# Weights as the stationary operand in both matmuls of the first feed-forward

### Which function is being tuned?

```python
xn = _layernorm(x)                                  # 2048 tokens x 128
vals, idx = jax.lax.top_k((xn @ Wr.T).T, 64)        # per expert, 48 experts
w = jax.nn.softmax(vals, axis=-1)
xg = xn[idx]                                        # 48 x 64 x 128
h = gelu(jnp.einsum('ecd,esdm->ecsm', xg, W1) + b1[:, None])   # s = 4, m = 128
y = jnp.einsum('ecsm,esmk->ecsk', h, W2) + b2[:, None]         # k = 32
y = y.reshape(E, cap, D) * w[..., None]
out = jnp.zeros_like(xn).at[idx.reshape(-1)].add(y.reshape(-1, D))
```

### What does the change do?

In the first matmul W1 is now stationary, in eight pieces of 128x128, and 64 token columns move past each, so the hidden values come out transposed and the four transposes go. b1 is added as a column straight from that bank, and Gelu runs in place over two buffers in turn. In the second matmul W2 is stationary (128x32, eight pieces, 64 columns moving); its result is transposed too, so b2 is added as a column by a new VectorE operation, and a new transposition (`back`) turns the rows for the weighting. Weighted rows go back into the gathered rows' own buffer. Sixteen gathers are issued before the first scatter instead of six, the other eight before every second scatter, and the indices are turned into columns one attention tile earlier. Left out of the diff below: the load and transposition of b2 ahead of the stage, the removal of the pair indicator, and semaphore names and counts.

```diff
-    SLOT_STEP = 12
+    SLOT_STEP = 11
+    AHEAD0 = 16
...
-        pairind = sb("pairind", [2, P])
-        b2p = mem1[0:2, S:S + NP * D].rearrange("p (n d) -> p n d", d=D)
+        b2_in = sb("b2_in", [E0, D])
+        b2T = sb("b2T", [P, E0])
+        yT = sb("yT", [P, 2, P])
         xg = mem1[:, 5 * S:5 * S + NP * D].rearrange("p (n d) -> p n d", d=D)
         xgT = sb("xgT", [P, 2, P])
         hb = sb("hb", [P, 2, 512])
         hg = sb("hg", [P, 2, 512])
-        y_sb = sb("y_sb", [P, 4, D])
+        xs_in = sb("xs_in", [P, 4, D])
...
+        def h_bank(p):
+            return pS[:, p % 2, 0:512]
+        def yT_bank(p):
+            return pS[:, p % 2, 512:512 + P]
+        def h_out(p):
+            return (hg, hb)[p // 2 % 2][:, p % 2, :]
...
-            for p in range(6):
+            for p in range(AHEAD0):
                 gather(p)
             pool.wait_ge(sm["s_accz"], 16 * NACC)
             for p in range(NP):
-                if p + 6 < NP:
-                    gather(p + 6)
+                if p % 2 and AHEAD0 + p // 2 < NP:
+                    gather(AHEAD0 + p // 2)
                 pool.wait_ge(sm["s_ysc"], p + 1)
                 if p >= 2:
                     pool.wait_ge(s_sc[p % 2], 16 * (p // 2))
                 pool.indirect_dma_start(out=acc_rows,
                                         out_offset=bass.IndirectOffsetOnAxis(ap=s_idx[:, p:p + 1], axis=0),
-                                        in_=y_sb[:, p % 4, :], in_offset=None,
+                                        in_=xg[:, p, :], in_offset=None,
                                         compute_op=ALU.add).then_inc(s_sc[p % 2], 16)
...
-                    pe.wait_ge(sm["s_hr"], p - 1)
-                for e in range(2):
-                    last = nc.tensor.matmul(pS[64 * e:64 * e + 64, p % 2, 0:512], xgT[:, p % 2, 64 * e:64 * e + 64],
-                                            w1r[:, p % RING, NS * e:NS * e + NS, :], start=True, stop=True)
+                    pe.wait_ge(sm["s_hbias"], p - 1)
+                for n in range(2 * NS):
+                    e = n // NS
+                    last = nc.tensor.matmul(h_bank(p)[:, 64 * n:64 * n + 64], w1r[:, p % RING, n, :],
+                                            xgT[:, p % 2, 64 * e:64 * e + 64], start=True, stop=True)
                 last.then_inc(sm["s_h"], 1)
-            def turn_h(p):
-                pe.wait_ge(sm["s_hr"], p + 1)
-                if p >= 2:
-                    pe.wait_ge(sm["s_hbias"], p - 1)
-                for s in range(NS):
-                    last = nc.tensor.transpose(pS[:, p % 2, 512 + P * s:512 + P * s + P], hb[:, p % 2, P * s:P * s + P], ident[:, :])
-                last.then_inc(sm["s_ht"], 1)
 
             def down(p):
                 pe.wait_ge(sm["s_gelu"], p + 1)
                 if p == 0:
-                    pe.wait_ge(sm["s_b2load"], 16)
                     pe.wait_ge(sm["s_w2load"], 64)
                     pe.wait_ge(sm["s_cc"], 4)
                     pe.wait_ge(sm["s_fin"], NT)
                 if p >= 2:
-                    pe.wait_ge(sm["s_ysc"], p - 1)
-                yb = (pM, pH)[p % 2]
-                nc.tensor.matmul(yb[:, 0:D], pairind[:, :], b2p[:, p, :], start=True, stop=False,
-                                 skip_group_check=True)
+                    pe.wait_ge(sm["s_yt"], p - 1)
                 for n in range(2 * NS):
                     e, s = n // NS, n % NS
-                    last = nc.tensor.matmul(yb[64 * e:64 * e + 64, KY * s:KY * s + KY],
-                                            hg[:, p % 2, 64 * n:64 * n + 64], w2s[:, (2 * p + e) * NS + s, :],
-                                            start=False, stop=(n == 2 * NS - 1), skip_group_check=True)
-                last.then_inc(sm["s_y"], 1)
+                    last = nc.tensor.matmul(yT_bank(p)[KY * s:KY * s + KY, 64 * e:64 * e + 64],
+                                            w2s[:, (2 * p + e) * NS + s, :], h_out(p)[:, 64 * n:64 * n + 64],
+                                            start=True, stop=True)
+                last.then_inc(sm["s_yd"], 1)
+            def back(p):
+                pe.wait_ge(sm["s_yt"], p + 1)
+                if p >= 2:
+                    pe.wait_ge(sm["s_ysc"], p - 1)
+                nc.tensor.transpose((pM, pH)[p % 2][:, 0:D], yT[:, p % 2, :], ident[:, :]).then_inc(sm["s_y"], 1)
 
             spread(0)
             for p in range(NP):
                 up(p)
                 if p + 1 < NP:
                     spread(p + 1)
-                if p:
-                    turn_h(p - 1)
                 if p >= 2:
                     down(p - 2)
-            turn_h(NP - 1)
+                if p >= 3:
+                    back(p - 3)
             down(NP - 2)
+            back(NP - 3)
             down(NP - 1)
+            back(NP - 2)
+            back(NP - 1)
...
+            def bias_y(p):
+                dve.wait_ge(sm["s_yd"], p + 1)
+                if p >= 2:
+                    dve.wait_ge(sm["s_y"], p - 1)
+                nc.vector.tensor_tensor(yT[:, p % 2, :].rearrange("p (e c) -> p e c", e=2),
+                                        yT_bank(p).rearrange("p (e c) -> p e c", e=2),
+                                        b2T[:, 2 * p:2 * p + 2].unsqueeze(2).to_broadcast([P, 2, 64]),
+                                        ALU.add).then_inc(sm["s_yt"], 1)
             def scale_y(p):
                 dve.wait_ge(sm["s_y"], p + 1)
-                if p >= 4:
-                    dve.wait_ge(s_sc[p % 2], 16 * (p // 2 - 1))
-                nc.vector.tensor_scalar(y_sb[:, p % 4, :], (pM, pH)[p % 2][:, 0:D], w_col[:, p:p + 1], None,
+                nc.vector.tensor_scalar(xg[:, p, :], (pM, pH)[p % 2][:, 0:D], w_col[:, p:p + 1], None,
                                         ALU.mult).then_inc(sm["s_ysc"], 1)
 
             lift(0)
             def bias_h(p):
-                dve.wait_ge(sm["s_ht"], p + 1)
-                if p >= 2:
-                    dve.wait_ge(sm["s_y"], p - 1)
-                nc.vector.tensor_tensor(hg[:, p % 2, :].rearrange("p (e s c) -> p e s c", e=2, s=NS),
-                                        pS[:, p % 2, 512:1024].rearrange("p (s e c) -> p e s c", s=NS, e=2),
-                                        b1T[:, 2 * NS * p:2 * NS * (p + 1)].rearrange("p (e s) -> p e s", e=2)
-                                        .unsqueeze(3).to_broadcast([P, 2, NS, 64]), ALU.add).then_inc(sm["s_hbias"], 1)
+                dve.wait_ge(sm["s_h"], p + 1)
+                if p >= 4:
+                    dve.wait_ge(sm["s_yd"], p - 3)
+                nc.vector.tensor_tensor(h_out(p).rearrange("p (n c) -> p n c", n=2 * NS),
+                                        h_bank(p).rearrange("p (n c) -> p n c", n=2 * NS),
+                                        b1T[:, 2 * NS * p:2 * NS * (p + 1)].unsqueeze(2).to_broadcast([P, 2 * NS, 64]),
+                                        ALU.add).then_inc(sm["s_hbias"], 1)
 
             for p in range(NP):
                 if p + 1 < NP:
@@ -1256,8 +1269,13 @@
                 if p:
                     bias_h(p - 1)
                 if p >= 2:
-                    scale_y(p - 2)
+                    bias_y(p - 2)
+                if p >= 3:
+                    scale_y(p - 3)
             bias_h(NP - 1)
+            bias_y(NP - 2)
+            scale_y(NP - 3)
+            bias_y(NP - 1)
...
-            def gelu_h(p):
+            for p in range(NP):
                 act.wait_ge(sm["s_hbias"], p + 1)
-                nc.scalar.activation(hg[:, p % 2, :], hg[:, p % 2, :], ACT.Gelu).then_inc(sm["s_gelu"], 1)
-            for p in range(NP):
-                act.wait_ge(sm["s_h"], p + 1)
-                if p >= 2:
-                    act.wait_ge(sm["s_ht"], p - 1)
-                nc.scalar.copy(hb[:, p % 2, :], pS[:, p % 2, 0:512]).then_inc(sm["s_hr"], 1)
-                if p:
-                    gelu_h(p - 1)
-            gelu_h(NP - 1)
+                nc.scalar.activation(h_out(p), h_out(p), ACT.Gelu).then_inc(sm["s_gelu"], 1)
```

More of the change, by code:

```diff
@@ L192, in build @@
         smallW = sb("smallW", [P, E1, 6])
-        xs_in = y_sb
         xlT = sb("xlT", [P, P])
@@ L240, in build @@
         names = ("s_const s_xrows s_zero s_ones "
-                 "s_st s_mv s_ve s_sd s_rstd s_xn s_wload s_wrload s_bload s_b1load s_b2load s_w2load "
+                 "s_st s_mv s_ve s_sd s_rstd s_xn s_wload s_wrload s_bload s_b1load s_w2load "
                  "s_wtr s_wt s_xtr s_xt s_joined s_joined_out s_lg s_lgc s_pj s_pje_a s_pje_v "
@@ L249, in build @@
                  "s_fin2 s_perm s_btr s_bte s_mscr s_ot s_ote s_pj1 s_fin1 s_vz s_vo s_smw s_lnb "
-                 "s_xgt s_xge s_h s_hr s_ht s_hbias s_gelu s_y s_ysc s_accz s_sum s_sum_pool s_out").split()
+                 "s_xgt s_xge s_h s_hbias s_gelu s_yd s_yt s_y s_ysc s_accz s_sum s_sum_pool s_out").split()
         sm = {n: sem(n) for n in names}
@@ L336, in _ @@
```

(19 more changed lines are left out.)

### Where does the old version spend its time?

How to read it: one execution, slowest core, us unless ns; L and a number is a source line. 1 busy time by engine, 2 the same in 40 slices (tenths; PEclk the granted TensorE clock), 3 DMA queues, 4 the chain that set the end, 5 groups by cost and what they waited for, 6 DMA issues and landing times. The chain is left out here.

```text
span 628.4 us, 10229 instructions
## 1 busy us (share of the span) xinstructions
PE 523.0 (83%) x3597; PEld 297.1 (47%) x3597; DVE 402.8 (64%) x840; ACT 319.0 (51%) x622; POOL 165.9 (26%) x183
## 2 busy tenths in 40 slices
PE   3988859899983064597699999999999999999893
PEld 3556648556552023173233555545555455564321
DVE  6389934244441778169867878778777787875135
ACT  2443434454431164334057576666666667666663
POOL 2000001268884424001155202112021110211663
PEclk9999979999997575755579999999999999999986
DMA  4999930199335972121101101201112011000112
GB/s 124 291 282 143 235 86 8 55 223 217 43 44 93 313 201 108 67 110 80 56 26 55 67 27 36 79 13 67 37 29 81 16 59 44 17 6 13 27 39 71
DMA packets 100424, 56.34 MB, mean 90 GB/s; under 512 B 29924, under 2 KB 95742, under 8 KB 99198
## 3 DMA queue, kind: packets, MB, share of 16 engines
q1 hardware_dynamic: 95126, 50.45, 30.7%
q0 software_dynamic: 5248, 5.25, 5.1%
HBM read 40.38 MB, written 15.27 MB: 89 GB/s over the span
## 5 line engine op out<-in xcount | busy, mean ns | idle before, releaser
L1638 ACT ACTIVATE qk_mem<-pT 128x512 f32<-128x512 f32 (+3 forms) x320 | 147.8, 493 | 113.4 <-PE pT L870 107.9
L1332 DVE TENSOR_REDUCE negm<-pS 128x1 f32<-128x640 f32 (+3 forms) x128 | 128.8, 1020 | 24.4 <-PE pS L848 23.0
L845 PE MATMUL pS<-w1r 72*128 72x512 bf16 (+3 forms) x384 | 109.2, 361 | 10.1 <-DMA w1r<-k_scr 6.6
L870 PE MATMUL pT<-w1r 75*128 75x512 bf16 (+3 forms) x320 | 102.4, 336 | 3.8 <-DMA w1r<-m_scr 1.9
L558 POOL TENSOR_SCALAR_AFFINE_SELECT qk_mem<-qk_mem 128x512 f32<-128x512 f32 x64 | 42.7, 667 | 220.9 <-ACT qk_mem L1638 193.8
L885 PE MATMUL pM<-qk_mem,xnT 128*32 128x512 f32 (+3 forms) x768 | 83.6, 506 | 6.0 <-ACT qk_mem L1638 2.5
L1328 DVE TENSOR_REDUCE negm<-pS 128x2 f32<-128x256 f32 (+1 forms) x64 | 52.4, 819 | 13.3 <-PE pS L848 13.2
L848 PE MATMUL pS<-causal,identb 128*128 128x128 bf16 x256 | 58.3, 237 | 0.0
L845 PEld LDWEIGHTS pS<-w1r 72*128 72x128 bf16 x384 | 38.4, 107 | 29.6 <-DMA w1r<-k_scr 7.5
L496 POOL DMA_INDIRECT mem<-xn_rows,g_idx x24 | 23.6, 984 | 108.3 <-DVE s_idx L1212 101.3
L870 PEld LDWEIGHTS pT<-w1r 75*128 75x128 bf16 x320 | 32.4, 103 | 36.6 <-ACT qk_mem L1638 23.4
(11 more groups left out here) (278 smaller groups left out, 852.3 us busy)
## 6 DMA issues: line engine op xcount, KB each, us to landing
w1r<-in_L_ffn_W_dram SPq DMA_DIRECT2D x24, 512.0 KB, 5.2
w1r<-q_scr SPq DMA_DIRECT2D x24, 192.0 KB
w1r<-k_scr SPq DMA_DIRECT2D x24, 192.0 KB
acc_rows<-s_sb SPq DMA_DIRECT2D x4, 1024.0 KB, 10.1
w1r<-acc_rows SPq DMA_DIRECT2D x16, 256.0 KB, 5.1
w2s<-in_L_ffn_W_dram SPq DMA_DIRECT2D x4, 768.0 KB, 13.1
mem<-in_L_ffn_w_dram SPq DMA_DIRECT2D x1, 2048.0 KB, 10.0
mem<-in_L_ffn_w_dram SPq DMA_DIRECT2D x8, 256.0 KB, 6.5
```

The costliest lines, as they stand in the source:

```text
L845: last = nc.tensor.matmul(pS[:, u % 2, at:at + w], stack(0, g)[0:KQ, h, qt * P:qt * P + P], stack(1, g)[0:KQ, h, k0:k0 + w], start=True, s ...
L870: nc.tensor.matmul(bank, stack(1, g)[0:KM, j, kt * P:kt * P + P], stack(0, g)[0:KM, j, q0:q0 + cols], start=True, stop=True).then_inc(sm[" ...
L1332: nc.vector.tensor_reduce(negm[:, j, qt:qt + 1], pS[:, u % 2, 0:keys], AX.X, ALU.max, negate=True).then_inc(sm["s_um"], 1)
L1638: nc.scalar.activation(pr1[:, n % 2, j, 0:cols], pT[:, j % 2, 0:cols], ACT.Exp, scale=SC1).then_inc(sm["s_e1"], 1)
```

### How fast was the old version?

| what | before |
|---|---|
| time, three executions | median 628.88 us (628.68 to 635.64) |
| span of the profiled execution (it has no time of its own listed beside those three) | 628.4 us |
| PE busy, share of the span | 523.0 us, 83% |
| DVE busy | 402.8 us, 64% |
| ACT busy | 319.0 us, 51% |
| POOL busy | 165.9 us, 26% |
| mean granted TensorE clock | 0.895 |
| first transposition of the stage on PE to the last scatter's start on POOL | 120.99 to 195.43 us |

### Faster or slower?

Change in run time: +7.5%.

The changed kernel takes 679.36 us (median of 4 executions, 678.25 to 682.34) against 630.71 us for the kernel before beside it: the ratio, taken from fast executions alone, is 1.0755, 95% interval 1.0683 to 1.0826. It is 7.6% slower. The profiled execution spans 676.2 us and the mean granted TensorE clock is 0.815; before, the span was 628.4 us and the clock 0.895.

What follows compares the result with a forecast made beforehand. TensorE (2.84 us a pair) and POOL (3.18) were taken to bound the stage closely together; some 4 us from TensorE's shorter pairs and about 2 us of gather waits gave about 6 us less, 622.5 us, range 617 to 629.

Steps and rivals of the forecast that it cites:

- a row of the attention at full clock: TensorE, first matmul: the attention's 2.05 us for 16 such instructions, about 0.115 each, put it from 1.21 to about 1.8 us.
- the sum of 2.6 to 2.65 us a pair: TensorE's work per pair: first matmul about 1.8 us, two transposes about 0.23, second matmul near 0.55, instead of 2.84.
- the forecast 189 us: End of the stage on POOL: the last scatter should start near 189 us instead of 195.43.
- 1.8 + 0.115 against 1.21 + 0.70: TensorE per pair: new first matmul and a transpose at about 0.115 us, against the old first matmul and its transpositions.
- some 4: Saving in us over 24 pairs from TensorE's shorter pairs, 2.6 to 2.65 us instead of 2.84.
- 55.7 us: POOL from first to last scatter: 24 scatters at 1.89 us and 8 gathers at 1.29, against 66 us before.
- The named way to the other side: First matmul's loads not hidden: 16 pieces 2.3 us or more, a pair over 3.1, about 634 us; slower by over 2%: 0.06.

### Why was the prediction wrong?

The forecast was 622.5 us, 617 to 629; measured were 679.36.

**The main cause: TensorE's clock fell to half in the second of the 24 pairs and stayed there to the end of the stage.** The forecast priced the new first matmul, sixteen instructions with a 128x128 load and 64 moving columns each, from a row of the attention at full clock, about 0.115 us each and 1.8 us a pair. The size was right: pair 0 took 1.83 us. The step that failed is the unspoken one behind it and behind the sum of 2.6 to 2.65 us a pair, that a price read at full clock holds for the whole stage. From the second pair on the granted clock was 0.50 (1.2 GHz), the same sixteen took 3.44 us, and a pair took 4.94 us instead of the forecast 2.6 to 2.65. Of these 2.3 us the clock is 4.94 - 3.11 = 1.83: the same pairs took 3.11 us at full clock in a kernel that had 512 superfluous moving columns added in its first twelve pairs. The other 0.5 us is point two. Over 24 pairs that is about 44 and 12 us, together the 56 us that lie between the forecast 189 us and the measured 245.11 us for the start of the last scatter.

That the clock is the cause is shown from both sides. With 512 superfluous columns added to every pair the clock stayed at 1.00 and the kernel took 662.5 us, 17 us less for more work. With the added columns in only the first three pairs, one and the same program took 640.02 us in the execution whose mean clock was 0.890 and 677 to 685 us in three at 0.80 to 0.82: 37 us or more go with the clock. (Of the faster execution only the time and the mean clock are known.) And with VectorE's order turned round (point two), the added columns of three pairs took the kernel from 668.93 us, at 0.50 from the third pair on, to 628.59, at 1.00 throughout the stage.

What loses it is shown in part. Before it fell, TensorE had run the first matmul's sixteen loads with short pieces, with waits of 0.53 and 0.38 us for the transposed tokens. The clock fell in all nine executions of the three kernels that begin the stage in this way (mean clocks 0.806 to 0.824; in one of the three the waits were 0.62 and 0.47 us). With the first matmul put back (512 columns moving) and the same two waits, the clock stayed at 1.00 and the kernel took 623.87 us; the kernel before has these waits too, at 1.00. With the first three pairs filled by added columns and no wait for the bias, it stayed too (628.59 us, 11 executions), with the new first matmul in all 24 pairs. So the waits alone don't lose it, and the new matmul doesn't where the entry is filled; the changed kernel has both at once, and turning VectorE's order round, which leaves the entry as it is, doesn't save it (668.93 us). How much of either suffices wasn't measured. Nor is it the instructions alone that decide: with added columns in the first three pairs and a wait of 1.07 us for the bias in the third, the clock fell in three executions of four, and with the same instructions and the same wait up to there, and columns in later pairs too, it didn't.

The Trainium skill's page "TensorE: Matmul & The Clock Gate" (Part 1, "What's actually happening") says that "the default state is throttled, and activity releases the throttle", with levels of 1.2 and 2.4 GHz. The two levels agree with the traces (0.50 and 1.00). But a high busy share and the full clock did not go together here: at 0.50 TensorE was busy for 78.48 of 80 us in the changed kernel, and in the kernel with columns in the first twelve pairs it held 1.00 while busy for 25.70 of 30.

**Point two, a missed wait.** The forecast added up TensorE's own work. Even at full clock the changed kernel's pairs take 3.11 us: two banks take the first matmul's results in turn, so a first matmul needs the bias of the pair two before it to have emptied its bank, and VectorE runs that bias only after a copy that needs the transposition behind the first matmul in between. So a transposition, a copy and a bias stand one after the other between two first matmuls. With that order turned round and the clock held, a pair took 2.56 us, so the forecast of TensorE's own work, 2.6 to 2.65, was a little high. With the order alone turned round the clock still fell, and the kernel took 668.93 us.

**Point three, the two halves of the change.** The whole gain lies outside the first matmul's half. With the first matmul put back, and its four transposes with it, a pair took 2.32 us instead of 2.84, and the kernel was 1.3% faster than before (ratio 0.9872, 0.978 to 0.9964). The forecast that the second matmul, with W2's 32-column loads, would be cheap was right and too careful: 0.36 us at full clock instead of 0.55. The first matmul's half gains nothing even where the clock holds: 1.81 us and 0.21 for the transposition behind it, against 1.01 and 0.70 for five transpositions where it was put back. In the forecast's own terms it was no gain either (1.8 + 0.115 against 1.21 + 0.70). A slip in the sum changes little: 1.8, 0.23 and 0.55 make 2.58 us a pair, which over 24 pairs is 6 us less than before and not "some 4". And 2.05 us over 16 pieces are 0.128 each; 0.115 is nearer the distance between starts, which came out at 1.83 / 16 = 0.114.

The Trainium skill says on the same page ("LDWEIGHTS (loading the stationary operand)") that a load's time follows the stationary operand's columns and not its partitions. The runs agree in direction on the columns: sixteen 32-column pieces took 0.36 us, sixteen 128-column ones 1.81 us. All of them load 128 partitions, so no run here shows the other half.

**Point four, POOL.** The forecast let 55.7 us pass between the first and the last scatter where GpSimd's queue of gathers and scatters binds. With clock and order mended it was 194.29 - 134.42 = 59.9 us: scatters that waited for earlier ones to land lengthen it, one by 2.11 us, and the last come every 2.0 us and not every 1.89. So the last scatter started 5.3 us behind the forecast 189 us, although TensorE's pairs took the forecast time; the columns of three pairs, about 0.86 us each, are in that too.

**The named way to the other side**, that the loads would not be hidden behind the matmuls ahead of them (634 us), was the wrong danger: the loads were as well hidden as forecast (1.83 us for sixteen pieces at full clock), and a slower clock was not among the rivals at all.

### What carries over to other kernels?

When a change turns long moving operands into short ones with a load each, price it at both clocks, and look at the granted clock of that stage in the first profile after: TensorE can be 98% busy at half speed. Count beside TensorE's own work the longest chain between two of its uses of one bank, in the order in which the other engines run their queues. Where the clock hangs on a stage's entry, what TensorE does in its first pairs can be worth more than a microsecond in each later one: here, with VectorE's order turned round, added columns in three pairs took 668.93 us to 628.59. And when a change has two halves, measure each alone: all but the first matmul's swap gave 623.87 us, the lowest median of any kernel here.

### What did the hardware show that was not expected?

- One mix of work ran at either clock. The changed kernel's plain pairs held 1.00 for 30 us when columns stood ahead of them (one execution), and 0.50 for 80 us when not.
- Work that held the clock did not win it back: pairs with 512 added columns ran at 1.00 from the start of the stage (4.02 us each), and at 0.50 (6.65 us each) after the clock had fallen, with TensorE busy for 26.65 of 27 us (one execution, four pairs).
- It can tip either way in one program: with columns in the first three pairs the clock fell right after a wait of 1.07 us in the profiled execution, and one execution of four took 640.02 us at a mean clock of 0.890. With columns in all pairs TensorE met the same wait of 1.07 us after the same instructions, and the clock stayed at 1.00.
